# A macaron transformer layer: Q and K of two head pairs made inside FFN 1, V in blocks of 256 columns, GpSimd's side work spread out

## The chip, the cores and the metric

One core of one Trainium2 chip. The metric is the device time of one launch in microseconds, the lower the better; a run is compared by the median.

## The reference

`x` is 4 sequences of 512 tokens with 128 features, float32. Three sublayers with residuals:

```python
x = x + 0.5 * ffn(layernorm(x), ...)     # FFN 1
x = x + attn(layernorm(x), ...)          # 16 heads of 64, causal
x = x + 0.5 * ffn(layernorm(x), ...)     # FFN 2, the same weights

def ffn(x):
    x_attn = (layernorm(x)*g + b) @ attn_w + attn_b + x
    g = x_attn.reshape(2, 8, 128, 128)   # 8 experts get fixed slices of the tokens
    h = gelu(einsum('metd,edf->metf', g, w1) + b1)
    y = einsum('metf,efd->metd', h, w2) + b2
    return gelu(y @ next_w + next_b)

def attn(x):
    x = layernorm(x)*w + b
    q, k, v = x @ W_q + b_q, x @ W_k + b_k, x @ W_v + b_v     # per head
    pattern = softmax(where(causal, q @ k.T * 64**-0.5, -inf))
    return (pattern @ v) @ W_o + b_o
```

## The kernel before, in words

Five engines run instruction lists written out by hand, one function per engine, tied by counting semaphores; each list runs in order, so the place of an instruction in it is its priority. SP issues nearly all DMAs.

**FFN 1** (`ffn_from_experts`, `experts` on TensorE; `ffn` on ScalarE) goes over experts 0 to 7. For one expert TensorE runs `hidden` (8 matmuls into two banks), ScalarE its Gelu, TensorE `output` (8 matmuls), ScalarE the y, TensorE `next_dense` (4 matmuls), VectorE `next_bias`, ScalarE `finish` (Gelu), VectorE `residual` (for experts 6 and 7 GpSimd does it). In the last experts sequences 0 and 2 are already prepared for attention: `norm_stats` and `norm_twice` on VectorE with the power on GpSimd (`rstd`, L411), `transpose_x` on TensorE, `x_affine` (L824) on VectorE, `high` (L597, the fp32r part of x) on ScalarE, `x_low` (L829, the remainder) on VectorE. Every projection is then a `split_matmul` (L1021 to L1023): low times high, high times low, high times high. K and Q of head pair 0 are made here, evacuated twice each: `qk_high` (ScalarE, L601) and `qk_low` (VectorE, L834). SP copies xT_hi and xT_lo of the sequence at hand to xcur (`stage_x`, L378), which V is projected from.

**Attention** is a walk over 32 steps, g = 8 b + p, of sequence b and head pair p (two heads). In step g TensorE runs: the scores of g (L1210, four query tiles for two heads, 8 chunks), `times_v` of g-2 (L1239), K and Q of g+1, one V projection (512 columns of one tile of 128 tokens, `project_v`), and the transposes of g-1 (L1223, six groups). VectorE masks each chunk and takes the row maximum (`mask_max`, L901), adds the V bias (`evac_v`, L884), takes reciprocals, copies half the transposes (L917) and makes `qk_low`. ScalarE does the eight exponentials (L617), `qk_high`, the other transposes (L627) and the output of times_v (`evac_z`, L634). GpSimd divides the probabilities by the row sums (`divide`, L460, in two halves of four chunks, the second after VectorE's second reciprocal), and splits z into two parts (`split_z`, L479 and L481).

V of a sequence is made in the steps ahead of it; for sequence 0 there are none, so V's first half of the columns comes from one projection before the walk, one in step 0 and two in step 1 (two of them in bank ZT, `evac_first_v`), and another follows in step 1 for the second half.

Side work lies between: x of sequences 1 and 3 is transposed in steps 3 and 7 (`transpose_tiles`, L1028), and `x_affine`, `high`, `x_low` follow in steps 4 and 8. The layer norms of these sequences run in steps 2, 3 and 5, 6: `norm_stats` in the first, `rstd` on GpSimd at that step's end, `norm_twice` (L707) in the second; those of FFN 2 start in steps 11 and 27 (`norm_once`, L699, in the step after). `add_bo` (L440, the output bias added to x_res, four instructions of 128 columns per sequence) runs on GpSimd for sequences 0 and 2 in FFN 1, for 1 and 3 at the start of steps 4 and 8. `split_wo` (the two parts of W_o, halves of 512 columns) is GpSimd's after `split_z` in steps 5 and 6. With p = 1 and b > 0 TensorE adds `out_proj_split` (L1257), 24 matmuls of 512 columns.

GpSimd's step, as it was:

```python
def step(b, p):
    g = b * NP + p
    if g in (4, 8):
        add_bo(1 if g == 4 else 3)
    divide(g, p, 0)
    divide(g, p, 1)
    if 2 <= g < SPLIT + 2:
        split_z(*before(b, p, 2))
    if g in (5, 6):
        split_wo(g - 5)
    norm = norm_work(g)
    if norm and norm[2] == 0:
        rstd(norm[0])
```

Of the kernel before, what the change touches and what calls it, by code (L numbers as in the profile page):

```python
# [26 lines left out]
def macaron_kernel(nc, resid, W_q, W_k, W_v, W_o, b_q, b_k, b_v, b_o, aln_w, aln_b,  # L27
# [84 lines left out]
    with ExitStack() as ctx:  # L112
# [15 lines left out]
        bv_row = sb("bv_row", [P, H * DH])  # L128
        bo_row = sb("bo_row", [P, D])
# [21 lines left out]
        xcur_hi = sb("xcur_hi", [P, S], F32R)  # L151
        xcur_lo = sb("xcur_lo", [P, S], F32R)
# [85 lines left out]
        v_first_full = sem("v_first_full")  # L238
        v_first_read = sem("v_first_read")
# [8 lines left out]
        xcur_in = sem("xcur_in")  # L248
# [91 lines left out]
        def _(sp):  # L340
# [28 lines left out]
            sp.dma_start(bv_row[:], b_v.rearrange("(a h) e -> a (h e)", a=1).broadcast_to([P, H * DH])  # L369
                         ).then_inc(bv_in, 16)  # L370
            sp.dma_start(bo_row[:], b_o.rearrange("(a d) -> a d", d=P).broadcast_to([P, D])).then_inc(bo_in, 16)
# [4 lines left out]
            def stage_x(b):  # L376
                for dst, src in ((xcur_hi, xT_hi), (xcur_lo, xT_lo)):
                    sp.dma_start(dst[:].bitcast(F32), src[:, b, :].bitcast(F32)).then_inc(xcur_in, 16)  # L378

            sp.wait_ge(xhi_ready, 1)  # L380
            sp.wait_ge(xlo_ready, 1)
            stage_x(0)
            for b in range(1, B):

                sp.wait_ge(xlo_ready, min(b + 2, B))
                sp.wait_ge(misc_full, (b - 1) * NP + 4 + 2)
                stage_x(b)
# [10 lines left out]
        def _(pool):  # L398
# [34 lines left out]
            for n in range(4, 6):  # L433
                rstd(n)

            def add_bo(b):

                pool.wait_ge(normed_twice, TB * (norm_of(1, b) + 1))
                for t in range(b * TB, (b + 1) * TB):
                    pool.tensor_tensor(x_res[:, t, :], x_res[:, t, :], bo_row[:], ALU.add).then_inc(bo_added, 1)  # L440

            pool.wait_ge(bo_in, 16)
            add_bo(0)
            add_bo(2)

# [17 lines left out]
            def split_wo(half):  # L463

                if half == 0:
                    pool.wait_ge(wo_in, 16)
                cols = slice(half * 512, half * 512 + 512)
                flat = [x[:].rearrange("p j d -> p (j d)")[:, cols] for x in (wo, wo_hi, wo_lo)]
                pool.tensor_copy(flat[1], flat[0]).then_inc(wo_cast, 1)
                pool.wait_ge(wo_cast, half + 1)  # L470
                pool.tensor_tensor(flat[2], flat[0], flat[1], ALU.subtract).then_inc(wo_ready, 1)

# [10 lines left out]
            def step(b, p):  # L483
                g = b * NP + p
                if g in (4, 8):
                    add_bo(1 if g == 4 else 3)
# [4 lines left out]
                if g in (5, 6):  # L491
                    split_wo(g - 5)
# [10 lines left out]
        def _(act):  # L503
# [11 lines left out]
            def ffn(f):  # L515
# [44 lines left out]
                def experts(k):  # L560
# [23 lines left out]
                finish(E - 2)  # L584
                if f == 0:
                    qk_high(2, q_hi, 0, C_BQ, banks[6])
# [49 lines left out]
            def step(b, p):  # L636
# [7 lines left out]
                for s in range(CPP):  # L644
                    exp_chunk(g, p, s)
                    if g < 2 and s == 3:
# [4 lines left out]
                if g in (4, 8):  # L651

                    act.wait_ge(xin_ready, 2 + g // 4)
                    high(1 if g == 4 else 3)
# [21 lines left out]
        def _(dve):  # L676
# [197 lines left out]
            next_bias(0, 7)  # L874
            qk_low(2, q_lo, q_hi, 0, C_BQ, banks[6])
# [3 lines left out]
            def evac_v(t, half, use):  # L879


                dve.wait_ge(misc_full, use + 1)
                cols = slice(half * 512, half * 512 + 512)
                dve.tensor_tensor(v_sb[:, t, cols], MISC[:], bv_row[:, cols], ALU.add).then_inc(misc_free, 1)  # L884

            evac_v(0, 0, 0)

            def evac_first_v(n):

                dve.wait_ge(v_first_full, n + 1)  # L890
                dve.tensor_tensor(v_sb[:, 2 * n + 1, 0:512], ZT[:], bv_row[:, 0:512], ALU.add).then_inc(v_first_read, 1)
# [28 lines left out]
            def add_out(b):  # L920

                dve.wait_ge(out_back, b + 1)
                tiles = x_res[:, b * TB:b * TB + TB, :].rearrange("p t d -> p (t d)")
                dve.tensor_tensor(tiles, ZT[:], tiles, ALU.add).then_inc(out_added, 1)

            def step(b, p):
# [4 lines left out]
                if g == NP + 2:  # L931
# [465 lines left out]
```

## Time and profile before

| | us |
|---|---|
| median of 3 runs | 411.83 |
| lowest, highest | 411.74, 414.94 |
| the profiled execution | 411.79 |
| its span | 409.8 |

The profile is of one execution. PE is TensorE, PEld its weight loads, DVE VectorE, ACT ScalarE, POOL GpSimd, SP SyncE. Times run from the start of the span. L12 is line 12 of the kernel before. A row of the timeline is one instruction or several of a kind in a row (x4), with the start, the time they took together, and in brackets how long the engine had been idle and who ended it. TensorE's granted clock is at full in all stretches shown. Steps 0 to 9 start at 50.64, 56.51, 65.33, 74.22, 83.54, 92.41, 102.30, 113.28, 122.59 and 131.47 us.

### The profile page before, as it was taken

What the parts mean: (1) busy time and instruction counts of PE and PEld (TensorE: products, weight loads), DVE (VectorE), ACT (ScalarE), POOL (GpSimd) and SP (SyncE); (2) the same over time, 40 slices, a digit from 0 to 9 for tenths busy, and PEclk for the clock granted to TensorE, in tenths of its full rate; (3) what the DMA queues carried; (4) which work ended last, traced back from release to release, by engine and by line L of the source; (5) the groups of instructions that cost most, each with busy time, mean ns of one, the idle gap of its engine ahead of it and who ended that gap; (6) DMA issues with size and microseconds to landing.
All of it is one profiled execution on the core that took longest, in us unless ns stands there. A gap on an engine that the chain in (4) does not pass through costs nothing.

```text
span 409.8 us, 8243 instructions
## 1 busy us (share of the span) xinstructions
PE 396.3 (97%) x2799; PEld 303.5 (74%) x2799; DVE 307.5 (75%) x1029; ACT 295.9 (72%) x824; POOL 263.3 (64%) x356
## 2 busy tenths in 40 slices
PE   7999989999899999999999999999999999999995
PEld 6888767776677777677778767777777776679885
DVE  5879689989788659998873888788749998554332
ACT  3556798887777767878883888888758879824463
POOL 4377358897999937989785678788835866511000
PEclk9999999999999999999999999999999999999999
DMA  7991100001000000000000001000041000001511
GB/s 201 267 282 51 53 2 2 2 1 54 0 2 2 0 3 0 33 22 1 2 2 0 2 2 51 2 2 0 3 144 63 2 0 2 2 0 54 154 54 50
DMA packets 24307, 16.03 MB, mean 39 GB/s; under 512 B 7181, under 2 KB 21066, under 8 KB 24266
## 3 DMA queue, kind: packets, MB, share of 16 engines
q1 hardware_dynamic: 24112, 15.43, 13.2%
q8 instruction: 23, 0.38, 0.4%
q14 instruction: 18, 0.15, 0.1%
q10 hardware_dynamic: 154, 0.07, 0.1%
HBM read 12.35 MB, written 1.05 MB: 33 GB/s over the span
## 4 chain that ended last, share of the span: by engine, by line
PE 77%; DVE 13%; POOL 4%; ACT 3%; issue 1%; POOLq 0%; DVEq 0%; ACTq 0%
PE bank L1239 13%; PE bank L1223 13%; PE bank L1210 12%; PE bank L1108 7%; PE bank L1119 7%; PE bank L1021 5%; DVE prob L901 4%; PE bank L1257 4%; PE bank L1022 4%; PE bank L1023 4%; POOL prob L460 2%; ACT prob L617 2%; DVE probT L917 2%; PE bank L1248 2%; PE bank L1134 2%; DVE q_lo L834 1%
## 5 line engine op out<-in xcount | busy, mean ns | idle before, releaser
L460 POOL TENSOR_TENSOR prob<-prob,row_rec 128x384 f32<-128x384 f32 (+3 forms) x256 | 177.1, 724 | 67.4 <-DVE row_rec L908 67.2
L617 ACT ACTIVATE prob<-prob,neg_max 128x128 f32<-128x128 f32 (+3 forms) x256 | 140.2, 549 | 31.3 <-DVE neg_max L901 31.1
L901 DVE CUSTOM_DVE_ANT_0 prob<-bank,mask 128x128 f32<-128x128 f32 (+3 forms) x256 | 109.4, 484 | 26.3 <-PE bank L1210 25.7
L1223 PE MATMUL bank<-ident,prob 128*128 128x128 f32 x640 | 85.9, 273 | 2.0 <-DVE probT L917 1.3
L1223 PEld LDWEIGHTS bank<-ident,prob 128*128 128x128 f32 x640 | 74.9, 141 | 15.6 <-DVE probT L917 1.9
L1239 PE MATMUL bank<-probT,v_sb 128*64 128x256 f32 (+3 forms) x512 | 76.0, 439 | 0.0
L917 DVE COPY probT<-bank 128x512 f32<-128x512 f32 (+1 forms) x96 | 56.3, 596 | 22.6 <-PE bank L1223 20.5
L1239 PEld LDWEIGHTS bank<-probT,v_sb 128*64 128x64 f32 x512 | 33.9, 136 | 42.8 <-issue 38.2
L627 ACT COPY probT<-bank 128x512 f32<-128x512 f32 (+1 forms) x96 | 48.5, 511 | 14.8 <-PE bank L1223 12.8
L1210 PE MATMUL bank<-k_hi,q_lo 64*128 64x128 f32 (+3 forms) x256 | 45.1, 346 | 4.1 <-DVE q_lo L834 3.1
L617 ACT ACTIVATION_READ_ACCUMULATOR prob<-prob,neg_max 128x1 f32 x256 | 47.9, 187 | 0.0
L1210 PE MATMUL bank<-k_lo,q_hi 64*128 64x128 f32 (+3 forms) x256 | 41.7, 319 | 0.0
L1210 PE MATMUL bank<-k_hi,q_hi 64*128 64x128 f32 (+3 forms) x256 | 41.6, 318 | 0.0
L521 ACT ACTIVATE prob<-bank,consts 128x256 f32<-128x256 f32 x64 | 26.1, 475 | 11.6 <-PE bank L1108 11.3
L1210 PEld LDWEIGHTS bank<-k_hi,q_lo 64*128 64x128 f32 x256 | 24.4, 185 | 13.1 <-issue 5.4
L411 POOL TENSOR_TENSOR st_rstd<-st_var,half_pow 128x8 f32<-128x8 f32 (+1 forms) x10 | 13.9, 1391 | 29.4 <-DVE st_var L691 29.4
L481 POOL TENSOR_TENSOR z_lo<-x_norm,z_hi 128x512 fp32r<-128x512 f32 x24 | 30.8, 1284 | 1.9
L1021 PE MATMUL bank<-xT_hi,wproj_lo 128*128 128x512 f32 x64 | 31.2, 487 | 0.1
L1108 PE MATMUL bank<-x0T,w_sb 128*128 128x256 f32 x128 | 30.0, 381 | 0.3 <-DVE x0T L750 0.3
L1119 PE MATMUL bank<-prob,w_sb 128*128 128x256 f32 x128 | 30.1, 379 | 0.0
L834 DVE SCALAR_TENSOR_TENSOR k_lo<-bank,consts,k_hi 128x512 fp32r<-128x512 f32 x32 | 23.7, 741 | 7.3 <-ACT k_hi L601 7.3
L1108 PEld LDWEIGHTS bank<-x0T,w_sb 128*128 128x128 f32 x128 | 23.8, 190 | 4.1 <-issue 0.6
(109 smaller groups left out, 634.5 us busy)
## 6 DMA issues: line engine op xcount, KB each, us to landing
w_sb<-in_L_ffn_w SPq DMA_DIRECT2D x32, 256.0 KB, 5.0
xcur_hi<-xT_hi SPq DMA_DIRECT2D x4, 256.0 KB, 2.3
xcur_lo<-xT_lo SPq DMA_DIRECT2D x4, 256.0 KB, 2.5
out_x<-x_res SPq DMA_DIRECT2D x8, 128.0 KB, 1.8
x_res<-in_L_attn_resid_stream SPq DMA_DIRECT2D x2, 256.0 KB, 4.9
probT<-in_L_attn_W_q SPq DMA_DIRECT2D x1, 512.0 KB, 6.9
probT<-in_L_attn_W_k SPq DMA_DIRECT2D x1, 512.0 KB, 8.7
probT<-in_L_attn_W_v SPq DMA_DIRECT2D x1, 512.0 KB, 7.4
```

Of the source, the lines that this page charges most:

```text
L460: pool.tensor_tensor(chunk, chunk, row_rec[:, p % 2, s:s + 1].broadcast_to([P, P * (qi + 1)]), ALU.mult).then_inc(prob_ready, 1)
L481: pool.tensor_tensor(z_lo[:, p, :], z_staged(g), z_hi[:, p, :], ALU.subtract).then_inc(z_split, 1)
L617: act.activation(chunk, chunk, ACT.Exp, bias=neg_max[:, p % 2, s:s + 1], scale=-1.0, accum_out=row_sum[:, p % 2, s:s + 1]).then_inc(exp_do ...
L627: act.copy(probT[:, p % 2, h, PT_AT[c]:PT_AT[c] + PT_WIDTH[c]], bank[:, 0:PT_WIDTH[c]]).then_inc(pt_evac[1], 1)
L901: dve.tensor_tensor_reduce(prob[:, p % 2, h, Q_AT[qi]:Q_AT[qi] + w], src, mask[:, S - w:S], -SCALE, BIG, ALU.add, ALU.min, neg_max[:, p % ...
L917: dve.tensor_copy(probT[:, p % 2, h, PT_AT[c]:PT_AT[c] + PT_WIDTH[c]], bank[:, 0:PT_WIDTH[c]]).then_inc(pt_evac[0], 1)
L1021: pe.matmul(out_ap, lo_w, hi_x, start=True, stop=False)
L1108: ins = pe.matmul(H_BANK[par][c // 2][:, (c % 2) * 256:(c % 2) * 256 + 256].rearrange("p (m t) -> p m t", m=MB), w1_sb[:, e % NW, c * P:(c ...
L1119: ins = pe.matmul(Y_BANK[par][:, 0:MB * P], w2_sb[:, e % NW, c, :], hT[:, par, c, :], start=(c == 0), stop=(c == FC - 1))
L1210: ins = pe.matmul(CHUNK_BANK[s + h][:, at:at + w], a[rows, p % 2, q], c[rows, p % 2, 0:w], start=(n == 0), stop=(n == 2))
L1223: ins = pe.transpose(bank[:, at + (qi - key) * P:at + (qi - key + 1) * P], prob[:, p % 2, h, Q_AT[qi] + key * P:Q_AT[qi] + (key + 1) * P], ...
L1239: ins = pe.matmul(ZT[h * DH:(h + 1) * DH, key * P:S], v_sb[:, key, cols], probT[:, p % 2, h, PT_OF_KEY[key]:PT_OF_KEY[key] + w], start=(ke ...
```

## The change

- FFN 1 makes K and Q of pairs 0 and 1. TensorE runs `first_qk` (K and Q of pair 0) after `hidden(7)` and ahead of `next_dense(5)`; K of pair 1 after `output(6)`, in bank 4, then `next_dense(6)` ahead of `output(7)`; Q of pair 1 after `output(7)`, in bank 3. Step 0 projects no K and Q. ScalarE's and VectorE's lists follow that order.
- xT_hi of sequence 0 is cast on GpSimd, and all other `x_low` run there too.
- x of sequence 2 leaves FFN 1 for step 8; that of sequence 3 goes from step 7 to step 19 (`X_STEPS`: TensorE transposes in the step named, the rest is one step later).
- V is projected from xT_hi and xT_lo; xcur and its DMAs go. V of sequence 0: its first 512 columns in blocks of 256 for two tiles at a time (two in step 0, one each in steps 1 and 2), its last 512 in steps 3 and 4, and two more side blocks at the end of steps 4 and 5 in bank ZT, evacuated at the start of the next step.
- GpSimd: `add_bo` is one instruction a sequence, in steps 3, 10, 14 and 18; `split_wo` in quarters, in steps 1, 5, 6 and 7.

```diff
+        if g < 3:
+            return slice(2 * (g % 2), 2 * (g % 2) + 2), slice(256 * ((g + 1) // 2), 256 * ((g + 1) // 2) + 256)
...
+    SIDE_V = {0: (slice(2, 4), slice(0, 256)), 4: (slice(2, 3), slice(512, 1024)), 5: (slice(3, 4), slice(512, 1024))}
+    X_STEPS = {3: 1, 8: 2, 19: 3}
...
 # SP
-            sp.wait_ge(xhi_ready, 1)
-            sp.wait_ge(xlo_ready, 1)
-            stage_x(0)
...
 # GpSimd
+            pool.wait_ge(xin_ready, 1)
+            pool.tensor_copy(xT_hi[:, 0, :], xT[:, 0, :]).then_inc(xhi_ready, 1)
...
+                tiles = x_res[:, b * TB:(b + 1) * TB, :]
+                pool.tensor_tensor(tiles, tiles, bo_row[:].broadcast_to([P, TB, D]), ALU.add).then_inc(bo_added, 1)
-            pool.wait_ge(bo_in, 16)
-            add_bo(0)
-            add_bo(2)
...
+            def x_low(b):
+                pool.wait_ge(xhi_ready, b + 1)
+                pool.tensor_tensor(xT_lo[:, b, :], xT[:, b, :], xT_hi[:, b, :], ALU.subtract).then_inc(xlo_ready, 1)
...
-                if g in (4, 8):
-                    add_bo(1 if g == 4 else 3)
                 divide(g, p, 0)
                 divide(g, p, 1)
                 if 2 <= g < SPLIT + 2:
                     split_z(*before(b, p, 2))
-                if g in (5, 6):
-                    split_wo(g - 5)
+                if g - 1 in X_STEPS:
+                    x_low(X_STEPS[g - 1])
+                if g in (1, 5, 6, 7):
+                    split_wo((1, 5, 6, 7).index(g))
+                if g == 3:
+                    pool.wait_ge(bo_in, 16)
+                if g in (3, 10, 14, 18):
+                    add_bo((3, 10, 14, 18).index(g))
 # ScalarE, FFN 1
-                            if e > TB * k:
+                            if e > TB * k and (f, e) != (0, E - 2):
                                 finish(e - 1)
-                        if f == 0 and e in (E - 3, E - 2):
-                            act.wait_ge(xin_ready, e - (E - 3) + 1)
-                            high(0 if e == E - 3 else 2)
+                        if f == 0 and e == E - 2:
+                            qk_high(1, k_hi, 0, C_BK, banks[5])
+                            qk_high(2, q_hi, 0, C_BQ, banks[6])
+                            finish(E - 3)
                         if f == 0 and e == E - 1:
-                            qk_high(1, k_hi, 0, C_BK, banks[5])
+                            qk_high(3, k_hi, 1, C_BK + 1, banks[4])
+                            finish(E - 2)
 # VectorE, FFN 1
-            next_bias(0, 4)
             dve.wait_ge(xin_full, 1)
             x_affine(0, banks[3]).then_inc(xin_ready, 1)
+            next_bias(0, 4)
             residual(0, 4)
-            x_low(0, 1)
+            dve.wait_ge(xhi_ready, 1)
+            dve.tensor_tensor(xT_lo[:, 0, :], xT[:, 0, :], xT_hi[:, 0, :], ALU.subtract).then_inc(xlo_ready, 1)
             next_bias(0, 5)
-            dve.wait_ge(xin_full, 2)
-            x_affine(2, banks[4]).then_inc(xin_ready, 1)
+            qk_low(1, k_lo, k_hi, 0, C_BK, banks[5])
+            qk_low(2, q_lo, q_hi, 0, C_BQ, banks[6])
             residual(0, 5)
-            x_low(2, 2)
-            qk_low(1, k_lo, k_hi, 0, C_BK, banks[5])
             next_bias(0, 6)
+            qk_low(3, k_lo, k_hi, 1, C_BK + 1, banks[4])
             next_bias(0, 7)
-            qk_low(2, q_lo, q_hi, 0, C_BQ, banks[6])
+            qk_low(4, q_lo, q_hi, 1, C_BQ + 1, banks[3])
...
-            evac_v(0, 0, 0)
 # VectorE, a step
+                if g - 1 in (4, 5):
+                    evac_side_v(g - 1)
                 for s in range(CPP - 1):
                     mask_max(b, p, s)
...
 # TensorE, FFN 1
+            def first_qk():
+                pe.wait_ge(wsplit_ready, 3)
+                pe.wait_ge(xhi_ready, 1)
+                pe.wait_ge(xlo_ready, 1)
+                pe.wait_ge(h_ready, (E - 1) * FC)
+                project_qk(0, 0, 1, banks[5])
+                project_qk(0, 0, 0, banks[6])
...
                         hidden(f, e + 1)
+                        if f == 0 and e == E - 2:
+                            first_qk()
                         if e > TB * k:
                             next_dense(f, e - 1)
...
+                    if f == 0 and e == E - 1:
                         pe.wait_ge(o_biased, E - 3)
-                        transpose_x(2, banks[4])
-                    if f == 0 and e == E - 1:
-                        pe.wait_ge(wsplit_ready, 3)
-                        pe.wait_ge(xhi_ready, 1)
-                        pe.wait_ge(xlo_ready, 1)
-                        project_qk(0, 0, 1, banks[5])
+                        project_qk(0, 1, 1, banks[4])
+                        pe.wait_ge(h_ready, (E - 1) * FC + 2)
+                        next_dense(f, e - 1)
...
                 experts(f, 1)
-                next_dense(f, E - 2)
                 if f == 0:
-                    project_qk(0, 0, 0, banks[6])
+                    pe.wait_ge(o_biased, E - 2)
+                    project_qk(0, 1, 0, banks[3])
+                else:
+                    next_dense(f, E - 2)
                 next_dense(f, E - 1)
 # TensorE, a step
+                if g == 1:
+                    pe.wait_ge(s_masked, 4)
                 scores(p, 0)
                 scores(p, 2)
+                if g == 0:
+                    pe.wait_ge(kq_ready, 4)
...
+                if g in (4, 5):
                     pe.wait_ge(z_ready, g - 1)
-                    transpose_tiles(ZT, lambda t: x_norm2[:, nb * TB + t, :]).then_inc(xin_full, 1)
+                    project_v(0, SIDE_V[g], ZT).then_inc(v_side_full, 1)
+                if g in X_STEPS:
+                    pe.wait_ge(normed_twice, TB * (norm_of(1, X_STEPS[g]) + 1))
+                    pe.wait_ge(z_ready, g - 1)
+                    transpose_tiles(ZT, lambda t: x_norm2[:, X_STEPS[g] * TB + t, :]).then_inc(xin_full, 1)
```

## Rows read from the trace of the kernel before

**Rows 1.** The page of the kernel before, part 1: busy time, share of the span, instructions.
```profile
PE 396.3 (97%) x2799; PEld 303.5 (74%) x2799; DVE 307.5 (75%) x1029; ACT 295.9 (72%) x824; POOL 263.3 (64%) x356
```

**Rows 2.** Windows, attention steps 0, 1, 5, 6, 9, 12, 16 and 17.
```profile
core 0: us, PE busy (x) PEld busy (x) DVE busy (x) ACT busy (x) POOL busy (x), PEclk, DMA share, GB/s
50.64:56.51 5.87, 4.49 (x34) 3.44 (x34) 5.36 (x21) 5.67 (x16) 3.13 (x6) 1.00 0.00 0
56.51:65.33 8.82, 8.32 (x61) 6.46 (x61) 7.87 (x27) 8.48 (x27) 5.99 (x10) 1.00 0.02 4
92.41:102.30 9.89, 9.15 (x71) 6.49 (x70) 9.82 (x35) 7.54 (x23) 7.61 (x11) 1.00 0.15 56
102.30:113.28 10.98, 9.17 (x72) 6.56 (x71) 8.71 (x29) 7.94 (x24) 9.97 (x14) 1.00 0.00 0
131.47:146.30 14.83, 14.63 (x96) 10.88 (x95) 8.86 (x27) 7.94 (x24) 12.04 (x15) 1.00 0.00 0
164.49:173.99 9.50, 9.00 (x70) 6.56 (x69) 8.57 (x28) 7.94 (x24) 8.57 (x12) 1.00 0.08 29
200.62:209.50 8.88, 8.88 (x71) 6.58 (x70) 7.25 (x25) 7.53 (x23) 7.35 (x11) 1.00 0.00 0
209.50:223.86 14.36, 14.36 (x94) 10.97 (x93) 7.83 (x25) 7.94 (x24) 10.63 (x14) 1.00 0.01 1
```

**Rows 3.** Chain of waits, tail of FFN 1: start us, us, what.
```profile
42.59 0.59 PE bank L1134 x4
43.18 0.44 PE bank L1028 x4
43.62 1.73 PE bank L1119 x8
...
48.22 0.23 PE bank L1021
...
48.92 0.46 PE bank L1134 x4
```

**Rows 4.** Timeline, VectorE and ScalarE, 42 to 66 us: start us, us, engine, what.
```profile
42.01 0.77 DVE L829 TENSOR_TENSOR xT_lo<-xT,xT_hi 128x512 fp32r<-128x512 f32 x1
...
50.29 1.28 ACT L593 ACT_TABLE_LOAD   x1
...
60.44 0.69 ACT L601 ACTIVATE q_hi<-bank,consts 128x512 fp32r<-128x512 f32 x1
...
63.64 1.47 ACT L627 COPY probT<-bank 128x512 f32<-128x512 f32 x3
```

**Rows 5.** Timeline, steps 4 to 7, VectorE, TensorE and GpSimd.
```profile
92.60 1.55 DVE L829 TENSOR_TENSOR xT_lo<-xT,xT_hi 128x512 fp32r<-128x512 f32 x1
...
94.67 0.28 DVE L901 CUSTOM_DVE_ANT_0 prob<-bank,mask 128x128 f32<-128x128 f32 x1
...
94.80 0.45 PE L1210 MATMUL bank<-k_hi,q_lo 64*128 64x384 f32 x2 [0.73 <-DVE probT L917]
...
100.85 3.61 POOL L460 TENSOR_TENSOR prob<-prob,row_rec 128x512 f32<-128x512 f32 x4 [1.22 <-DVE row_rec L908]
...
108.27 1.02 POOL L411 TENSOR_TENSOR st_rstd<-st_var,half_pow 128x4 f32<-128x4 f32 x1
...
109.32 1.92 DVE L707 TENSOR_SCALAR x_norm<-x_res,mean_var,st_rstd 128x128 f32<-128x128 f32 x4 [1.99 <-POOL st_rstd L411]
...
113.28 0.33 PE L1210 MATMUL bank<-k_hi,q_lo 64*128 64x128 f32 x2 [0.51 <-DVE q_lo L834]
```

**Rows 6.** Groups of instructions, GpSimd and VectorE: busy us, mean ns.
```profile
L481 POOL TENSOR_TENSOR z_lo<-x_norm,z_hi 128x512 fp32r<-128x512 f32 x24 | 30.8, 1284 | 1.9
...
L884 DVE TENSOR_TENSOR v_sb<-bank,bv_row 128x512 f32<-128x512 f32 x30 | 20.6, 686 | 0.0
...
L479 POOL CAST z_hi<-x_norm 128x512 fp32r<-128x512 f32 x24 | 14.7, 611 | 0.0
...
L440 POOL TENSOR_TENSOR x_res<-x_res,bo_row 128x128 f32<-128x128 f32 x16 | 7.0, 473 | 0.2 <-DVE x_norm L707 0.2
```

More of the change, by code:

```diff
@@ L368, in _ @@
             sp.dma_start(wo[:], W_o.rearrange("(j t) e d -> (t e) j d", t=2)).then_inc(wo_in, 16)
-            sp.dma_start(bv_row[:], b_v.rearrange("(a h) e -> a (h e)", a=1).broadcast_to([P, H * DH])
+            sp.dma_start(bv_row[:], b_v.rearrange("(a b h) e -> a b (h e)", a=1, b=1).broadcast_to([P, 1, H * DH])
                          ).then_inc(bv_in, 16)
-            sp.dma_start(bo_row[:], b_o.rearrange("(a d) -> a d", d=P).broadcast_to([P, D])).then_inc(bo_in, 16)
+            sp.dma_start(bo_row[:], b_o.rearrange("(a b d) -> a b d", a=1, d=P).broadcast_to([P, 1, D])
+                         ).then_inc(bo_in, 16)
             for e in range(NW, E):
                 load_expert(0, e)
-            def stage_x(b):
-                for dst, src in ((xcur_hi, xT_hi), (xcur_lo, xT_lo)):
-                    sp.dma_start(dst[:].bitcast(F32), src[:, b, :].bitcast(F32)).then_inc(xcur_in, 16)
-            sp.wait_ge(xhi_ready, 1)
-            sp.wait_ge(xlo_ready, 1)
-            stage_x(0)
[L383 to L387, printed above, removed]
             sp.wait_ge(out_full, B - 1)
@@ L461, in divide, with split_wo @@
                                        ALU.mult).then_inc(prob_ready, 1)
-            def split_wo(half):
-                if half == 0:
+            def split_wo(part):
+                if part == 0:
                     pool.wait_ge(wo_in, 16)
-                cols = slice(half * 512, half * 512 + 512)
+                cols = slice(part * 256, part * 256 + 256)
                 flat = [x[:].rearrange("p j d -> p (j d)")[:, cols] for x in (wo, wo_hi, wo_lo)]
                 pool.tensor_copy(flat[1], flat[0]).then_inc(wo_cast, 1)
-                pool.wait_ge(wo_cast, half + 1)
+                pool.wait_ge(wo_cast, part + 1)
                 pool.tensor_tensor(flat[2], flat[0], flat[1], ALU.subtract).then_inc(wo_ready, 1)
+            def x_low(b):
+                pool.wait_ge(xhi_ready, b + 1)
+                pool.tensor_tensor(xT_lo[:, b, :], xT[:, b, :], xT_hi[:, b, :], ALU.subtract).then_inc(xlo_ready, 1)
             def split_z(b, p):
@@ L583, in ffn @@
                 experts(1)
-                finish(E - 2)
                 if f == 0:
-                    qk_high(2, q_hi, 0, C_BQ, banks[6])
+                    qk_high(4, q_hi, 1, C_BQ + 1, banks[3])
+                else:
+                    finish(E - 2)
                 finish(E - 1)
@@ L645, in step @@
                     exp_chunk(g, p, s)
-                    if g < 2 and s == 3:
+                    if g == 1 and s == 3:
                         qk_high(g * 2 + 3, k_hi, par, C_BK + nxt, K_BANK)
@@ L650, in step @@
                     evac_z(*before(b, p, 2))
-                if g in (4, 8):
-                    act.wait_ge(xin_ready, 2 + g // 4)
-                    high(1 if g == 4 else 3)
+                if g - 1 in X_STEPS:
+                    act.wait_ge(xin_ready, X_STEPS[g - 1] + 1)
+                    high(X_STEPS[g - 1])
                 if 1 < g < G - 1:
@@ L979, in step @@
                     evac_pt(*before(b, p, 1), 2)
-                if g in (4, 8):
-                    x_low(1 if g == 4 else 3, 2 + g // 4)
             walk(step)
@@ L1181, in ffn_from_experts, with project_v @@
                 experts(f, 1)
-                next_dense(f, E - 2)
                 if f == 0:
-                    project_qk(0, 0, 0, banks[6])
+                    pe.wait_ge(o_biased, E - 2)
+                    project_qk(0, 1, 0, banks[3])
+                else:
+                    next_dense(f, E - 2)
                 next_dense(f, E - 1)
-            def project_v(t, half, bank=MISC):
-                cols = slice(half * 512, half * 512 + 512)
-                rows = slice(t * P, (t + 1) * P)
-                return split_matmul(bank[:], xcur_hi[:, rows], xcur_lo[:, rows],
-                                    wproj_hi[:, 2, cols], wproj_lo[:, 2, cols])
+            def project_v(b, place, bank):
+                tiles, cols = place
+                width = cols.stop - cols.start
+                for n, t in enumerate(range(tiles.start, tiles.stop)):
+                    rows = slice(t * P, (t + 1) * P)
+                    ins = split_matmul(bank[:, n * width:(n + 1) * width], xT_hi[:, b, rows], xT_lo[:, b, rows],
+                                       wproj_hi[:, 2, cols], wproj_lo[:, 2, cols])
+                return ins
             def project_qk(b, p, which, bank):
@@ L1287, in step @@
                     times_v(*before(b, p, 2))
[L1289 to L1290 removed]
+                if g > 0:
+                    pe.wait_ge(s_masked, g * CPP + 4)
+                if 0 < g < G - 1:
                     project_qk(nb, nxt, 1, K_BANK)
@@ L1296, in step @@
                     transposes(*before(b, p, 1), 0)
-                if g < G - 1 and g != 1:
+                if 1 < g < G - 1:
                     project_qk(nb, nxt, 0, Q_BANK)
```

107 lines of the change are left out of this document (44 added, 63 removed).

## The prediction

> **What bounds the kernel now.** I read the page first: TensorE is busy 97% of the span [rows 1], so an edit counts only where it takes TensorE work or TensorE waits away, or where another engine sets the pace. Then I cut the span at the start of each attention step (its first scores matmul) [rows 2]. A step g is one head pair of one sequence; the one from 200.62 is undisturbed: 8.88 us, all of it TensorE. Three kinds of stretch differ. Step 0 and step 1, the entry, leave TensorE idle 1.38 and 0.50 us, while ScalarE works 5.67 of 5.87 and 8.48 of 8.82 us: the entry goes by ScalarE. Steps 5, 6, 9 and 12 are longer than their work asks: step 5 is 9.89 us (+1.01), step 6 10.98 (+2.10), step 12 9.50 (+0.62), step 9 14.83, where step 17 (from 209.50), with the same work, takes 14.36, so +0.47. That is 4.2 us of stall. The remaining steps are at 8.88, plus 0.44 where x of a sequence is transposed.
>
> The timeline names the causes [rows 5]. In step 6 VectorE stands 1.99 us at norm_twice (L707) for GpSimd's rstd, which runs at 108.27, behind a split_wo half. VectorE's evacuations and q_lo come later, and TensorE waits for them: 1.81 us in all [rows 2], 0.51 of it at the first scores of step 7. Step 5 pays for x_low (L829): its 128x512 subtraction took 1.55 us at 92.60 while GpSimd divided, against 0.77 at 42.01 [rows 4]; the copy behind it held the last scores back 0.73. The one at step 8's end does the same to step 9. Step 12 waits for the rstd issued in step 11.
>
> **Entry, FFN 1's tail.** Prices: a split projection of 512 columns is three matmuls, 3 x 0.23 = 0.69 us; an expert's output() 1.73; next_dense() 0.46; four transposes 0.44 [rows 3]. Before, after hidden(7), TensorE ran next_dense(5), x2's transposes, output(6), K, output(7), next_dense(6), Q and then next_dense(7) at 48.92. After, x2's transposes go (-0.44) and two projections of pair 1 come in ahead of next_dense(7) (+1.38). There is also a new wait. first_qk stands ahead of next_dense(5) and needs xT_lo. On VectorE x_affine now precedes next_bias(4); finish(4), residual(4) and x_low follow in a row, so x_low ends near 43.3 rather than at 42.78 [rows 4]; hidden(7) is out at 42.59, so TensorE idles about 0.8 us. Queued behind that wait are next_dense(5) and output(6), and on ScalarE qk_high(1), finish(5) and the y of expert 6. The K of pair 1 (0.69) covers that last one (about 0.5 on ScalarE, a probT copy's size), so next_dense(6) waits at most 0.1. Sum: -0.44 + 1.38 + 0.8 + 0.1 = +1.8: next_dense(7) at about 50.7.
>
> xT_hi's cast moves from ScalarE to GpSimd, where it costs about the 0.61 us of L479 [rows 6]. GpSimd has only add_bo ahead of it there, which goes; it costs nothing while that queue is empty, else its delay adds to the 0.8.
>
> **Entry, steps 0 and 1.** ScalarE starts the Exp table load right after finish(7), at 50.29, and is then full until its last probT copy at 63.64 + 1.47 [rows 4]. All of that moves back by 1.8 us. Two of its four qk_high (0.69 each) [rows 4] have moved into the tail, so step 1's exponentials end at 63.64 + 1.8 - 1.37 = 64.1. The last transposes of step 1 need its first copy (1.47/3 = 0.5) and take 0.25. Before, a V projection of 0.69 followed them; now step 2 does: about 65.0 against 65.33, so **-0.3 us**. TensorE does five projections in steps 0 and 1 instead of eight, 2.1 us less, but that lies under ScalarE's chain. The other side of this step: with no wait for x_low at all it would be -1.1, and with one of 2 us +0.9. scores(4) of step 0 waits for kq_ready 4 (bank 3), perhaps 0.6 us; ScalarE is in its table load then, so it costs nothing.
>
> V in blocks of 256 columns: no row has a 128x256 fp32r matmul with full rows. The nearest are the 512-column ones (0.23 us) and the transposes with a weight load each (0.44/4 = 0.11) [rows 3]. I take half of 0.23; the bounds are 0.11 and 0.23 apiece, or up to +0.7 in step 1 (hidden by ScalarE) and +0.7 in step 2, which is TensorE's. The Trainium skill says in "TensorE: Matmul & The Clock Gate", section "The mechanism", that weight loads overlap matmuls in flight only when the row group differs. By that each 256-column matmul would carry its own load and the 0.7 would be due. The trace speaks against it here: transposes over all 128 rows come every 0.11 us, loads included.
>
> **Steps 4 and 5.** Each gets a side V, 0.69 us of TensorE, moved out of the entry where it was partly hidden: **+0.69** and +0.69. Their evacuation (L884, 0.69 us [rows 6]) comes before the masks of steps 5 and 6, where VectorE is otherwise early (it is idle 1.63 us of an undisturbed step [rows 2], part of it before the masks); I let it delay the masks by 0.1. In step 5 x_low leaves VectorE and its 1.01 us of stall goes: net **-0.32**. The new x_low on GpSimd has the shape of L481, 1.28 us [rows 6].
>
> **Step 6.** GpSimd's side work ahead of the rstd: add_bo(1) (4 x 0.47 = 1.9 at most [rows 6]) leaves step 4, x_low (1.28) enters it, add_bo(0) as one instruction enters step 3 (two full operands as in L481: 1.28; bounds 1.0 and 1.7), split_wo's half (0.61 + 1.28, the shapes of L479 and L481) in step 5 becomes a quarter, about 1.15. An undisturbed step leaves GpSimd 8.88 - 7.35 = 1.53 us [rows 2], and steps 4 and 5 are 0.69 longer, so it enters step 5 on time. There its second half of divisions waits for VectorE's reciprocal: it began at 100.85, when the masks had begun at 94.67, 2.26 into the step [rows 5]. Now step 5 starts at 92.41 - 0.3 + 0.69 = 92.8 and its masks 1.05 later, at 93.85: the divisions begin at 100.0. Add the four divisions (3.6), split_z (0.61 + 1.28 [rows 6]), the quarter (1.15) and the rstd (1.0), and it ends near 107.7, not 109.3. VectorE came to norm_twice at 109.32 - 1.99 = 107.33, 5.03 into step 6, which now starts at 102.4; it comes near 107.5 and waits 0.2. With it step 6's lateness of 2.10 falls to about 0.5 (0.2, and 0.3 for the busier VectorE): **-1.6 us**, bounds -2.1 and -0.6. What is late next is VectorE itself: 8.71 us busy in step 6 [rows 2] plus 0.69 is 9.4, more than 8.88.
>
> **The rest.** Transposes of x move from step 7 to 8 (nothing), and those of sequence 3's x come to step 19 in place of the one in the tail: **+0.44** in a stretch that TensorE sets. x_affine, high and x_low at step 20 are some 0.8, 0.7 and 1.28 us (sizes of rows 4 and 6) and fit in slack (VectorE 7.25, ScalarE 7.53, GpSimd 7.35 of 8.88 [rows 2]). Step 9 without x_low behind it: **-0.47**. Step 12's 0.62 stays: the rstd of step 11 keeps its place, and add_bo(1) in step 10 uses idle time of GpSimd. add_bo in steps 14 and 18 is 1.28 against 1.53 of slack. split_wo in steps 1, 6 and 7 is 1.15 against the same; in step 1 it ends about when step 2's divisions can start. The stage_x DMAs on SP go; nothing behind them in SP's queue was late.
>
> Sum: -0.3 + 0.69 - 0.32 - 1.6 + 0.44 - 0.47 = -1.56. The profiled execution was 411.79 us (span 409.8 and 2.0 around it), the median 411.83; the same thing. **Forecast 410.2 us.**
>
> **Rivals.**
> (a) The tail of FFN 1 becomes the bound, slower than before. Mechanism: a serial chain x_affine, GpSimd cast, x_low, K, Q, ahead of everything the Exp table load waits for. It decides when next_dense(7) moves back by more than 1.8 + 1.56 = 3.4 us. For it: the chain crosses four engines, and the ScalarE queue is strict. Against: each link has a row. If the wait is 2 us and the y of experts 6 and 7 come 0.5 late each, step 2 starts 2.1 later than forecast: 412.3.
> (b) The spreading doesn't do what it says: the rstd is still behind split_wo in step 5, VectorE has 0.69 more to do, and step 6 keeps its 2.10 (+1.6), step 5 half of its 1.0 or none: 411.9. For it: in steps 3 to 5 GpSimd gets 1.28 + 1.28 + 1.15, hardly less than the 1.9 + 1.9 before. Against: the work is further from the deadline, and the steps are longer.
> (c) More is gained: x_low is not waited for (-0.8) and step 6 has no stall (-0.5): 408.9. For it: a quieter GpSimd may let VectorE's norm_twice (1.92 us for four in rows 5) run faster.
>
> **How the numbers follow.** Forecast 0.45, (a) 0.18, (b) 0.15, (c) 0.22. The range holds all four centres, with 0.7 under (c) for the V and entry bounds and little over (a): 408.2 to 412.6. A measurement here tells about 1% (4.1 us) from no change. Faster by more (under 407.7) needs (c) plus 1.2 more: 0.08. Slower by more (over 415.9) needs (a) twice over: 0.03. Within 1%: 0.89. All cases but (a) and (b) lie below the time before.
>
> **What would show it.** Right: next_dense(7) near 50.7 and the table load near 52.1; step 2 near 65.0; steps 4 and 5 near 9.57, step 6 near 9.4, step 9 at 14.4, step 12 still near 9.5, step 19 at 9.3. Wrong: step 2 after 66 (a), step 6 at 10.5 or more (b), a V of 256 columns that takes 0.23 a matmul, or a step 20 over 9.2.

## The result and the profile after

| | before | changed |
|---|---|---|
| median, us (4 runs each) | 412.11 | 409.23 |
| lowest, highest | 411.74, 414.94 | 409.04, 409.49 |
| profiled execution, its span | 411.79, 409.8 | 409.04, 407.2 |

The ratio is 0.9908, with a 95% interval of 0.9879 to 0.9936. Forecast were 410.2 us and -1.6; measured is -2.9 (the spans: -2.6). The change is just under 1%, and 1 lies outside the interval.

Where steps start, in us from the start of the span, and what each took:

| step | before | changed | took before | took changed | difference |
|---|---|---|---|---|---|
| 0 | 50.64 | 50.81 | 5.87 | 4.31 | -1.56 |
| 1 | 56.51 | 55.12 | 8.82 | 8.96 | +0.14 |
| 2 | 65.33 | 64.08 | 8.89 | 8.90 | 0 |
| 4 | 83.54 | 82.30 | 8.87 | 9.58 | +0.71 |
| 5 | 92.41 | 91.88 | 9.89 | 9.58 | -0.31 |
| 6 | 102.30 | 101.46 | 10.98 | 9.27 | -1.71 |
| 9 | 131.47 | 128.91 | 14.83 | 14.36 | -0.47 |
| 12 | 164.49 | 161.46 | 9.50 | 9.50 | 0 |
| 19 | 233.18 | 230.17 | 8.87 | 9.31 | +0.44 |
| 31 | 344.82 | 342.26 | | | |

The windows of the changed kernel (steps 0, 1, 5, 6, 9, 12, 19) answer to [rows 2]:

```profile
core 0: us, PE busy (x) PEld busy (x) DVE busy (x) ACT busy (x) POOL busy (x), PEclk, DMA share, GB/s
50.81:55.12 4.31, 4.02 (x37) 3.29 (x36) 3.95 (x17) 3.94 (x13) 1.36 (x2) 1.00 0.00 0
55.12:64.08 8.96, 7.05 (x57) 5.64 (x56) 8.09 (x29) 8.96 (x28) 7.77 (x13) 1.00 0.01 3
91.88:101.46 9.58, 9.58 (x75) 7.03 (x74) 9.17 (x35) 7.53 (x22) 8.24 (x12) 1.00 0.01 3
101.46:110.73 9.27, 8.95 (x70) 6.57 (x70) 8.69 (x28) 7.45 (x22) 8.27 (x13) 1.00 0.00 0
128.91:143.27 14.36, 14.36 (x96) 10.95 (x95) 8.08 (x26) 8.00 (x24) 11.63 (x15) 1.00 0.00 0
161.46:170.96 9.50, 9.00 (x70) 6.56 (x69) 8.57 (x28) 7.94 (x24) 8.57 (x12) 1.00 0.00 0
230.17:239.48 9.31, 9.31 (x75) 6.98 (x74) 7.90 (x26) 7.53 (x23) 8.56 (x12) 1.00 0.00 0
```

In step 1 ScalarE works all 8.96 us and TensorE only 7.05: the entry goes by ScalarE now without a gap. TensorE is without one in steps 5 and 9 (9.58 of 9.58, 14.36 of 14.36) and keeps 0.32 us of idle time in step 6, where it had 1.81. The chain of waits of the changed kernel through the tail and the entry (start us, us, what) answers to [rows 3]:

```profile
41.11 1.73 PE bank L1102 x8
42.84 0.37 PE bank L1015
...
47.23 0.65 PE bank L1128 x4
...
50.31 0.59 PE bank L1128 x4
...
50.92 0.43 DVE zT L813
...
51.38 0.42 ACT zT L534
...
51.82 1.28 ACT L594
...
53.31 6.13 ACT prob L618 x24
59.44 0.58 ACT k_hi L602
60.02 0.57 ACT q_hi L602
60.59 2.61 ACT prob L618 x8
63.20 0.48 ACT probT L628
...
63.72 0.44 PE bank L1231 x2
```

The first K follows hidden(7) (41.11, eight matmuls) with next to no gap; from finish(7) at 51.38 on the chain is ScalarE's: table load, exponentials, k_hi and q_hi, exponentials, one probT copy, two transposes, step 2. Single rows of its timeline answer to [rows 4] and [rows 5]:

```profile
41.45 0.43 DVE L820 SCALAR_TENSOR_TENSOR x_res<-zT,x_res 128x256 f32<-128x256 f32 x1 [0.48 <-ACT zT L534]
41.79 0.69 DVE L863 TENSOR_TENSOR xT_lo<-xT,xT_hi 128x512 fp32r<-128x512 f32 x1
...
53.96 0.28 PE L1015 MATMUL bank<-wproj_hi,xT_lo 128*128 128x256 f32 x1
54.08 0.28 PE L1016 MATMUL bank<-wproj_lo,xT_hi 128*128 128x256 f32 x1
...
106.78 1.92 DVE L707 TENSOR_SCALAR x_norm<-x_res,mean_var,st_rstd 128x128 f32<-128x128 f32 x4 [0.29 <-POOL st_rstd L402]
```

residual(4) took 0.43 us and x_low 0.69 (0.77 before). A 128x256 V matmul follows the last at 0.12 us. norm_twice in step 6 waited 0.29 us for the rstd, not 1.99.

### The profile page after: what moved, and what is told of

Read it like the earlier page. It is cut to its first block, busy times and chain, and to the rows that moved or that the text cites. A ratio compares the mean times of both kernels' runs of the same rounds, so it can differ in the third digit from the quotient of the medians.

```text
span 407.2 us, 8256 instructions
## 1 busy us (share of the span) xinstructions
PE 396.5 (97%) x2811; PEld 304.3 (75%) x2811; DVE 302.3 (74%) x1026; ACT 295.0 (72%) x823; POOL 265.4 (65%) x352
## 2 busy tenths in 40 slices
DMA packets 23155, 13.93 MB, mean 34 GB/s; under 512 B 7053, under 2 KB 20938, under 8 KB 23114
## 3 DMA queue, kind: packets, MB, share of 16 engines
HBM read 12.35 MB, written 1.05 MB: 33 GB/s over the span
## 4 chain that ended last, share of the span: by engine, by line
PE 82%; DVE 10%; POOL 4%; ACT 3%; issue 1%; POOLq 0%; DVEq 0%; ACTq 0%
PE bank L1247 15%; PE bank L1231 14%; PE bank L1218 14%; PE bank L1113 6%; PE bank L1102 6%; PE bank L1015 6%; PE bank L1016 4%; PE bank L1017 4%; PE bank L1265 4%; DVE prob L900 2%; ACT prob L618 2%; POOL prob L449 2%; PE bank L1256 2%; PE bank L1128 1%; PE bank L1088 1%; PE bank L1035 1%
```

## The experiments

All step lengths below are of one profile each. The first expert starts between 9.24 and 10.40 us in them, though x arrives at 2.9 to 3.1 us in all; the cause was not traced. So stretches are compared. For the entry two are used: from the table load to step 2 (changed kernel: 51.82 to 64.08, 12.26 us), and from hidden(6), before which all profiles take the same 26.89 or 26.90 us from the first expert, to step 2 (36.36 to 65.33, 28.97 us, before; 36.15 to 64.08, 27.93 us, changed).

**x_low on VectorE again.**

```diff
-                if g - 1 in X_STEPS:
-                    x_low(X_STEPS[g - 1])
...
+                if g - 1 in X_STEPS:
+                    n = X_STEPS[g - 1]
+                    dve.wait_ge(xhi_ready, n + 1)
+                    dve.tensor_tensor(xT_lo[:, n, :], xT[:, n, :], xT_hi[:, n, :], ALU.subtract).then_inc(xlo_ready, 1)
```

> The changed kernel, but x_low of sequences 1, 2 and 3 runs on VectorE again, at the end of the step (4, 9, 20), as before. Theory (the 128x512 subtraction on VectorE is stretched by GpSimd's divisions and holds the last probT copy, so the next scores): step 5 goes from 9.58 back to 10.3 to 10.6, step 10 (after step 9) loses 0 to 0.5, step 21 0.5 to 1.0; in all +1.5 to +2.2 us, and the rstd of step 5 on GpSimd comes 1.28 earlier, which takes at most 0.4 off step 6. Rival (step 5 and 9 were late for GpSimd's queue, not for x_low): within 0.4 us of the changed kernel, or faster because GpSimd is relieved.

The added lines stand at the end of VectorE's step. 410.43 us. Step 5 took 9.78 (+0.20), step 6 9.82 (+0.55), step 21 9.34 (+0.46), step 9 as before: +1.2 in steps, under the theory's 1.5 to 2.2 and far over the rival's 0.4. The sign is the theory's, the place isn't. x_low took 1.13 us there, but step 5 lost only 0.20, behind a step 4 that is 0.7 longer than before; VectorE's reciprocal came later instead, so the divisions of step 5 began 7.93 us into it and not 7.18, and the rstd was late again for step 6.

**split_wo in halves in steps 5 and 6.**

```diff
-                cols = slice(part * 256, part * 256 + 256)
+                cols = slice(part * 512, part * 512 + 512)
...
-                if g in (1, 5, 6, 7):
-                    split_wo((1, 5, 6, 7).index(g))
+                if g in (5, 6):
+                    split_wo(g - 5)
```

> The changed kernel, but split_wo in two halves of 512 columns in steps 5 and 6 again. Theory (step 6 is set by the rstd behind split_wo): the rstd of step 5 ends 0.8 later, step 6 goes from 9.27 to about 10.0, nothing elsewhere: +0.7 to +0.8 us. Rival 1 (step 6 was mended by add_bo and x_low leaving, and the rstd has slack now): within 0.2. Rival 2 (VectorE's own load sets step 6): within 0.2 too, with VectorE's wait for the rstd under 0.3.

409.61 us. Step 6 took 10.05 (+0.78), no other step moved over 0.03; norm_twice in its timeline:

```profile
108.01 1.92 DVE L707 TENSOR_SCALAR x_norm<-x_res,mean_var,st_rstd 128x128 f32<-128x128 f32 x4 [1.05 <-POOL st_rstd L402]
```

Both rivals fall: the wait for the rstd grew by 0.76 (0.29 to 1.05) and step 6 by 0.78.

**add_bo of sequences 0 and 2 in FFN 1 again, behind the cast.**

```diff
+            pool.wait_ge(bo_in, 16)
+            add_bo(0)
+            add_bo(2)
...
-                if g in (3, 10, 14, 18):
-                    add_bo((3, 10, 14, 18).index(g))
+                if g in (10, 18):
+                    add_bo({10: 1, 18: 3}[g])
```

> The changed kernel, but add_bo of sequences 0 and 2 runs in FFN 1 again, right behind the cast of xT_hi, and not in steps 3 and 14. Theory (x_low came earlier than I forecast because GpSimd no longer adds beside residual(4) and x_low): residual(4) takes 0.67 again instead of 0.43 and x_low 0.77 or more instead of 0.69, the first K starts 0.3 to 0.8 us later than 42.74, and step 2 starts later by as much: +0.3 to +0.8 us in all. Rival (the durations of these two do not depend on GpSimd): K starts at 42.7 to 42.8 and the time is the same within 0.1; then step 3 may even gain a little from GpSimd's shorter queue.

411.28 us, +2.1 and far over the bound. Step 0 began at 53.07, 2.26 later, though x_affine began only 0.24 later. GpSimd and VectorE in its timeline:

```profile
41.52 2.67 POOL L433 TENSOR_TENSOR x_res<-x_res,bo_row 128x512 f32<-128x512 f32 x2
...
41.70 1.37 DVE L822 SCALAR_TENSOR_TENSOR x_res<-zT,x_res 128x256 f32<-128x256 f32 x1 [0.48 <-ACT zT L536]
42.99 1.75 DVE L865 TENSOR_TENSOR xT_lo<-xT,xT_hi 128x512 fp32r<-128x512 f32 x1
```

1.37 us instead of 0.43 and 1.75 instead of 0.69, beside two GpSimd additions of 1.3 and 1.4 us: each VectorE instruction ends only behind the end of one of them. The Trainium skill ("SBUF — State Buffer", section "SBUF: two separate sides") says that a VectorE instruction with two SBUF inputs and a reading GpSimd one exclude each other for the whole instruction. The trace agrees within 0.2 us: x_low waiting for GpSimd's end at 44.19 and then taking its own 0.69 would end at 44.88; it ended at 44.74. From hidden(7) to step 2 it is 25.04 us, where the changed kernel has 23.13 and 23.05 in its two profiles.

**rstd between the halves of the divisions.**

```diff
                 divide(g, p, 0)
+                norm = norm_work(g)
+                if norm and norm[2] == 0:
+                    rstd(norm[0])
                 divide(g, p, 1)
...
-                norm = norm_work(g)
-                if norm and norm[2] == 0:
-                    rstd(norm[0])
```

> The changed kernel, but GpSimd takes the power of a layer norm (rstd) between the two halves of the divisions instead of at the end of its step. Theory (the rest of step 6's and step 12's stall is VectorE waiting for rstd): step 6 goes from 9.27 to 8.9 to 9.0, step 12 from 9.50 to 8.9, nothing elsewhere: -0.8 to -1.0 us. Rival (what is left of step 6 is VectorE's own load, with the side V's evacuation in it): step 6 stays at 9.2 or more and only step 12 gains, -0.5 to -0.6. If the power delays the second half of the divisions so that transposes wait, it is slower.

408.38 us. Step 6 took 8.88 and step 12 8.88, the rest did not move: -1.0. So all that was left of both stalls was the rstd, and the side V's evacuation costs step 6 nothing.

**GpSimd's part alone, on the kernel before.** (x_low in steps 4 and 8, add_bo and split_wo as in the change.)

> The kernel before, with GpSimd's part of the change alone: add_bo as one instruction in steps 3, 10, 14 and 18, split_wo in quarters in steps 1, 5, 6 and 7, x_low of sequences 1 and 3 on GpSimd in steps 4 and 8. Everything in FFN 1, V and its staging as before. Theory (steps 5, 6 and 9 were late for x_low and the rstd): step 5 9.89 to 8.9 to 9.1, step 6 10.98 to 9.3 to 9.6, step 9 14.83 to 14.36, so -2.6 to -3.0 us in the walk, as much as the whole change gives; the entry stays or gains up to 0.5 as VectorE is no longer slowed by add_bo. Rival (the longer steps 4 and 5 of the change, with their side V, are what lets GpSimd and VectorE catch up): step 5 or 6 keeps over half of its stall and the sum is -1.5 or less.

The median is 410.89 us, but the ten executions spread: six lie at 409.55 to 411.37 and four at 412.97 to 413.96, and the one profiled is the longest. In it step 5 took 13.83 us, which neither theory had; step 6 9.78, step 9 14.36. GpSimd, SP and TensorE in its timeline:

```profile
95.48 1.30 POOL L489 TENSOR_TENSOR xT_lo<-xT,xT_hi 128x512 fp32r<-128x512 f32 x1
...
97.32 0.60 SPq L379 DMA_DIRECT2D xcur_lo<-xT_lo  x1
...
101.75 0.79 PE L1022 MATMUL bank<-wproj_hi,xcur_lo 128*128 128x512 f32 x1 [2.75 <-DMA xcur_lo<-xT_lo]
```

x_low runs at the end of GpSimd's list for step 4, the staging DMA goes out behind it, 3.0 us later than before (5.27 us into the step for 2.27), and V of step 5 waits 2.75 us for it. This copy took 4.4 us from issue to landing, the same one in the kernel before 2.5; with 2.5 the wait would be 0.8 (estimate), which is a likely reason for the shorter executions, but none of them was profiled. And two windows, before and behind the wait:

```profile
core 0: us, PE busy (x) PEld busy (x) DVE busy (x) ACT busy (x) POOL busy (x), PEclk, DMA share, GB/s
97.26:98.99 1.73, 1.73 (x12) 1.31 (x10) 1.66 (x10) 1.73 (x5) 1.38 (x3) 1.00 0.62 229
101.75:105.88 4.13, 4.13 (x15) 3.41 (x15) 0.74 (x2) 0.59 (x1) 3.97 (x6) 0.50 0.00 0
```

The granted clock is 1.00 before and 0.50 behind it, which is 1.2 instead of 2.4 GHz: 4.13 us for work that takes 2.1 at the higher clock (a V projection and twelve transposes, 0.69 and 1.41). It fell to 0.50 at about 101.0, within the wait, stood there until 107.5, which is 1.6 us into step 6, and was back at 1.00 by 108.0. In step 6 TensorE had no idle time (9.78 of 9.78), so its excess over 8.88 in this profile is the clock's, and tells nothing of the rstd.

**ScalarE and VectorE, one instruction more in the entry.**

```diff
                     load_table(ACT.Exp)
+                    act.copy(scratch[:], bv_row[:, 0, 0:512])
```

> The changed kernel with one ScalarE copy of 128x512 (about 0.6 us) more, right behind the Exp table load; its result is used by nothing. Theory (ScalarE's chain sets the entry): from the table load to the start of step 2 it takes 0.5 to 0.6 us more than the 12.26 of the changed kernel. Rival (VectorE's masks, GpSimd's divisions or TensorE set it): less than 0.2 more.

409.22 us, one execution, as of the next kernel. 12.78 us from table load to step 2, +0.52. Its chain shows the added 0.51 in line with the rest:

```profile
51.50 1.28 ACT L596
...
52.99 0.51 ACT scratch L592
53.51 6.13 ACT prob L620 x24
```

```diff
             dve.wait_ge(mask_ready, 1)
+            dve.tensor_tensor(scratch[:], bv_row[:, 0, 0:512], bv_row[:, 0, 512:1024], ALU.add)
```

> The changed kernel with one VectorE addition of 128x512 (about 0.7 us) more, between the last qk_low of FFN 1's tail and the first mask; its result is used by nothing. Theory (ScalarE's chain sets the entry and the masks run ahead of it since the change): step 2 starts 0 to 0.3 later, counted from the table load. Rival (the masks still set the pace, as in the chain of waits of the kernel before): 0.5 to 0.7 later.

409.97 us. 12.81 us from table load to step 2, +0.55. The number is the rival's, but the added instruction took 1.03 us beside GpSimd, so 0.48 of it was swallowed. The chain has changed over to VectorE, down to the masks of step 1 and the K projection behind them:

```profile
52.40 1.03 DVE scratch L875
...
56.78 1.20 DVE v_sb L881 x2
...
59.14 0.50 PE bank L1017
```

ScalarE sets the entry, and the masks are half a microsecond behind it.

**K and Q of pair 1 in step 0 again.**

```diff
-                        project_qk(0, 1, 1, banks[4])
...
-                    project_qk(0, 1, 0, banks[3])
```

> The changed kernel, but K and Q of pair 1 are made in step 0 again, as before; all else of the change stays. Theory (the two projections and their evacuations only change places on ScalarE's chain): the table load comes 1.3 to 1.5 earlier, the exponentials of steps 0 and 1 take 1.3 to 1.8 longer because the two qk_high and the waits for masks come back, and step 2 starts 0 to 0.5 us later than in the changed kernel; the walk behind it is the same. Rival (making pair 1 in FFN 1 is what gained the entry's 1.25): step 2 starts 1.0 or more later. Other rival (the move cost something and the gain is V's): step 2 starts earlier.

410.76 us. Table load to step 2 is 13.98, +1.7, as the theory had for that stretch. But the table load came no earlier: from hidden(7) to it 10.92 us, where the changed kernel has 10.87 and, in its second profile, 10.78. The chain says why:

```profile
44.61 1.74 PE bank L1111 x8
...
46.37 0.48 ACT x_norm L526
...
46.99 0.68 PE bank L1126 x4
```

After output(6), and again after output(7), TensorE waits for the y of its expert, 0.48 us on ScalarE and the latencies around it, 0.64 in all. The two projections of pair 1 (0.69 each) stand in just these waits. The first rival was right: making them there is nearly free, and without it the rest of the change gains nothing in the entry: hidden(6) to step 2 takes 29.31 us, against 28.97 before.

**add_bo and split_wo alone, on the kernel before.**

> The kernel before with add_bo as one instruction in steps 3, 10, 14 and 18 and split_wo in quarters in steps 1, 5, 6 and 7; x_low stays on VectorE and x is staged by DMA as before. Theory (x_low on GpSimd is what made the staged x 2.8 us late in step 5 of the spread-only kernel; without it the spread gives its gain): step 5 between 9.1 and 9.6 as x_low still sits ahead of the last probT copy, step 6 near 9.6 to 9.9, step 9 between 14.4 and 14.8: -1.5 to -2.5 us in the walk. Rival (the spread gives little without the side V's longer steps): step 6 over 10.5, less than 0.8 us in all.

x_low and the staging stay as before. 411.03 us: step 5 9.45, step 6 10.24, step 9 14.84, -1.2 us. Under the theory's range (1.5 to 2.5), over the rival's (0.8): in part both.

**GpSimd's part and V from x directly, on the kernel before.**

> The kernel before with GpSimd's part of the change, x_low of sequences 1 and 3 included, and with V projected from xT_hi and xT_lo directly, so without the staging DMAs. FFN 1, the side V and the steps of x stay as before. Theory (the 3.9 us that step 5 lost with the spread alone was the wait for the DMA and the slower clock behind it, nothing else): step 5 8.9 to 9.1, step 6 9.3 to 9.8, step 9 14.36, -2.4 to -3.0 us against the kernel before, which equals the whole change. Rival (x_low on GpSimd is late for V anyway): step 5 stays at 9.6 or more, TensorE waiting for xT_lo.

409.49 us. Step 5 took 8.88, step 9 14.36, so the DMA was all that step 5 had lost; step 6 kept 10.14, against 9.3 to 9.8 expected, with VectorE waiting 1.15 for the rstd. Against the kernel before -2.3 in steps: the theory's range was missed by a tenth, through step 6. In medians, against the kernel before on the same chip (412.35), it gives -2.9 where the changed kernel gives -3.5.

**A better version: rstd early, and one probT copy of step 1 ahead of ScalarE's last two exponentials.**

```diff
                     exp_chunk(g, p, s)
+                    if g == 1 and s == 5:
+                        evac_pt(*before(b, p, 1), 1)
```

> The changed kernel with rstd between the halves of the divisions, and in step 1 ScalarE's first probT copy ahead of its last two exponentials. Theory (ScalarE's chain ends the entry through that copy, for which TensorE waits 0.66): against the same kernel without the second edit, step 2 starts 0.2 to 0.6 us earlier counted from the table load (12.27 there), and the whole is 1.0 to 1.6 under the changed kernel. Rival (the exponentials that move back hold the copies that the scores of step 2 need): step 2 is longer by what step 1 gains.

The edit of rstd is that of the run above. 407.38 us; ratio to the kernel before 0.9877, interval 0.9859 to 0.9895. From the table load step 2 starts after 11.38 us instead of 12.27, but step 2 then takes 9.46 instead of 8.90: of 0.89 gained 0.33 stay. Its chain:

```profile
60.01 1.41 ACT prob L618 x4
61.42 0.47 ACT probT L628
61.89 1.22 ACT prob L618 x4
...
63.13 0.18 DVE row_rec L910
```

TensorE no longer waits for the copy; VectorE waits for the last exponential (63.13) and the copies and masks of step 2 for it.

**The changed kernel again.**

> The changed kernel once more, on the same chip as the improved version. Theory: its step lengths are those of its first profile within 0.05 us from step 1 on; what differs between profiles is when the first expert begins, by up to 1.2 us, as x and the weights arrive. Rival: step lengths themselves vary by some tenths, and then the readings above of 0.2 to 0.5 us are not safe.

408.88 us. From step 1 on every length was the first profile's within 0.02 us. The entry was not: step 2 began 27.39 us after hidden(6) instead of 27.93 (28.97 before). The first profile is the odd one. Four profiles with the same entry (the first, second and fourth experiment and this run) have 27.38 to 27.42. The difference lies ahead of hidden(7), which follows hidden(6) by 4.80 us in the first profile and by 4.34 in these and in the kernel before. There GpSimd had waited 3.82 us for W_v instead of 3.1, so its last split of it ended 0.5 us later, counted from hidden(6), and ran longer beside two residuals of VectorE (first profile, then this one):

```profile
32.31 2.42 DVE L820 SCALAR_TENSOR_TENSOR x_res<-zT,x_res 128x256 f32<-128x256 f32 x2 [0.15 <-ACT zT L534]
...
33.44 1.88 DVE L820 SCALAR_TENSOR_TENSOR x_res<-zT,x_res 128x256 f32<-128x256 f32 x2
```

## Why the prediction held, and where it did not

In the walk the mechanism and the place of each term were right, and it came out as summed: -1.26 forecast from step 2 on, -1.31 measured (step 4 +0.71 for +0.69, step 5 -0.31 for -0.32, step 6 -1.71 for -1.6, step 9 -0.47, step 19 +0.44, step 12 unchanged). V in blocks of 256 costs 0.12 a matmul, as taken, and not 0.23. Nothing of rivals (a) and (b) was seen; of (c) one half was, x_low was not waited for, while step 6 kept 0.4 us. norm_twice in step 6 took 1.92 us as before, so the quieter GpSimd that (c) counted on did nothing for it.

The mis-sized term is the entry: -0.3 forecast, -1.25 measured, all of the error. In part the -1.25 is chance: 0.21 of it was there at hidden(6), which came at 36.15 instead of 36.36, and W_v's late arrival in this profile took 0.5 away. Counted from hidden(6) the entry gained 1.04 in the first profile and 1.58 in the second. The forecast went wrong in three steps:

- "TensorE idles about 0.8 us" for x_low: it idled 0. I had taken residual(4) and x_low with the durations of a trace in which GpSimd added beside them, and had written only that add_bo "goes". The add_bo experiment shows what hung on this in the new order: 2.0 us when it comes back at that place (25.04 for 23.05). next_dense(7) came at 50.17 rather than 50.7, and the table load at 51.82 rather than 52.1. From hidden(6) to the table load the stretch grew by 1.19 in the second profile (13.93 to 15.12) for +1.8 forecast. In the first it grew by 1.74, but that is luck: 0.46 of it was lost ahead of hidden(7), for another reason than x_low.
- The table load to the first exponential took 1.40 us, not 1.65: before, it waited for the first mask. The forecast had moved this stretch unchanged.
- ScalarE was not quite "full" before. Busy 5.67 of 5.87 and 8.48 of 8.82 us looked so, but the missing 0.5 were small waits for masks, and the chain of waits from step 0 to step 2 has no ScalarE in it at all. It ran through VectorE, then one GpSimd division, and from 60.84 on through TensorE alone, whose three V projections stood between the transposes (start us, us, what):

```profile
52.80 0.60 DVE prob L901
...
54.02 0.47 DVE prob L901
...
54.59 0.72 DVE k_lo L834
55.32 0.46 DVE prob L901
...
55.79 0.67 DVE q_lo L834
...
58.87 1.84 POOL prob L460 x2
...
60.84 1.06 PE bank L1223 x8
61.90 0.23 PE bank L1021
...
63.29 1.41 PE bank L1223 x12
```

So "the entry goes by ScalarE" was not true of the kernel before, and the 2.1 us of projections that leave TensorE did not lie "under ScalarE's chain" there. It became true with the change; that the forecast's sum over ScalarE fits the changed kernel at all was luck. With scores of step 1 earlier the masks run ahead and 0.5 us of waits go: from the first exponential to the last probT copies it is 9.87 us (53.22 to 63.09) and was 11.70 (51.94 to 63.64), 1.83 less, of which two qk_high are 1.37. The added ScalarE copy (+0.52 of 0.51) and VectorE addition (+0.55 of 1.03) place the bound after the change.

Two right numbers had a wrong reason in part. Step 5: x_low's leaving VectorE accounts in the changed kernel for 0.20 in that step and 0.55 in the next; the 1.01 us of stall had other parts. Add_bo and split_wo alone took 0.44 of it (9.45), and x_low's leaving the remaining 0.57 (8.88). That x_low costs step 5 0.57 without the side V and 0.20 with it fits the 0.7 longer step 4 hiding the difference; no run changed the side V alone. Step 6: GpSimd's part with V read directly brings it to 10.14, with 1.15 of waiting for the rstd; the other 0.87 goes with that wait, which is 0.29 in the changed kernel. Pair 1 in step 0 leaves step 6 at 9.27, so it isn't the order in FFN 1; what is left is the longer steps 4 and 5, in which VectorE and GpSimd catch up. No run took the side V out of the changed kernel, so this is argued. If it holds, the side V costs 1.4 in its own steps and gives 0.87 back. I said (b)'s argument against, "the steps are longer", and did not put a number on it.

By these, the parts of the change in the first profile: GpSimd's part with V read directly -2.3; the side V +1.4 and -0.87; x of sequence 3 in step 19 +0.44; the start of hidden(6) -0.21, which no edit made; the entry from there on -1.04, in the second profile -1.58. What the rest of the change brings over GpSimd's part with V read directly is thus +1.0 in the walk and -0.9 or -1.4 in the entry (28.81 us from hidden(6) to step 2 to 27.93 or 27.39): next to nothing in one profile, -0.4 in the other. The medians on one chip are 409.49 and 408.88.

How the entry's gain splits: in the old order add_bo's leaving FFN 1 is worth 0.16. The three experiments on the kernel before have it out of FFN 1, and take 28.80 to 28.82 us from hidden(6) to step 2 instead of 28.97, though norm_twice fell from 3.04 to 2.36 us and residual(4) from 0.67 to 0.41. In the new order the same edit is worth 2.0, as first_qk waits for x_low right behind hidden(7). Pair 1 in FFN 1 is worth 1.9 on the changed kernel (29.31 to 27.39). What the V projections' leaving steps 0 and 1 gives was not tried apart; that stays open.

## What to carry to other kernels

When an edit empties one engine, take the durations of its neighbour from a stretch in which that engine is idle, not from the trace's same place (here VectorE beside GpSimd: 0.43 us or 1.37 for one instruction). A stall inside a chain of short waits (y of an expert) is room for work that is needed later anyway. And an engine busy 97% of a stretch may still be following another: the chain of waits says which, or one added instruction on each.

## What was not expected of the hardware

A 128x512 subtraction on VectorE took 0.69 us alone, 0.99 to 1.55 beside GpSimd's divisions and 1.75 beside its additions. In the profile of GpSimd's part alone TensorE's granted clock fell to 0.50 within 2.75 us of idle time in step 5 and stood there for 5.7 us of work behind it. A 256 KB copy within SBUF took 2.5 us from issue to landing in the kernel before and 4.4 in that profile.
